# Sums of squares from ScalarE's accumulator in the second edge stage of a four-layer graph network

### Which function is being tuned?

```python
def _layernorm(x, axis=-1, eps=1e-05):
    m = jnp.mean(x, axis=axis, keepdims=True)
    v = jnp.var(x, axis=axis, keepdims=True)
    return (x - m) / jnp.sqrt(v + eps)

x = _layernorm(x + _L0_gnn_ref(x, edge_attr_48, src, dst, L0_gnn_eps), axis=-1)
x = _layernorm(x + _L1_gnn_ref(x, edge_weight, src, dst), axis=-1)
x = _layernorm(x + _L2_gnn_ref(x, edge_weight1, ...), axis=-1)   # relu, two matrices per edge type, segment_sum
x = _layernorm(x + _L3_gnn_ref(x, ...), axis=-1)                  # theta, phi, segment_max
```

### What does the change do?

ScalarE squares one row slot of 48 elements at a time, with the accumulator's output going to that slot's column of `u`. The root waits for this and no longer for VectorE. VectorE's three row sums of squares (`spread_of`) and their semaphores are gone.

```diff
-            s_cen, s_sq, s_var, s_std, s_ln = ({k: scope.sem(f"b_{n}{k}") for k in (2, 3, 4)} for n in ("cen", "sq", "var", "std", "ln"))
+            s_cen, s_sq, s_std, s_ln = ({k: scope.sem(f"b_{n}{k}") for k in (2, 3, 4)} for n in ("cen", "sq", "std", "ln"))
...
                     def square(k, i, s):
                         y, d, q = big[k]
                         act.wait_ge(s_cen[k], i * U + s + 1)
-                        nc.scalar.activation(q[:, :, :], d[:, :, :], ACT.Square).then_inc(s_sq[k], 1)
+                        for t in range(T):
+                            last = nc.scalar.activation(q[:, t, :], d[:, t, :], ACT.Square, accum_out=few[k][1][:, t:t + 1])
+                        last.then_inc(s_sq[k], 1)
 
                     def root(k, i, s):
                         m, u, r, std = few[k]
-                        act.wait_ge(s_var[k], i * U + s + 1)
+                        act.wait_ge(s_sq[k], i * U + s + 1)
                         nc.scalar.activation(std[:, :], u[:, :], ACT.Sqrt, bias=(eps100 if k == 2 else lneps)[:, :], scale=1.0 / F).then_inc(s_std[k], 1)
...
-                    def spread_of(k, i, s):
-                        y, d, q = big[k]
-                        m, u, r, std = few[k]
-                        dve.wait_ge(s_sq[k], i * U + s + 1)
-                        nc.vector.tensor_reduce(u[:, :], q[:, :, :], AX.X, ALU.add).then_inc(s_var[k], 1)
-
...
                         part(add_up, i, s, 1, end)
-                        part(lambda *at: spread_of(2, *at), i, s, 0, end)
                         part(highest, i, s, 1, end)
...
                         part(norm3, i, s, 2, end)
-                        part(lambda *at: spread_of(3, *at), i, s, 2, end)
-                        part(lambda *at: spread_of(4, *at), i, s, 3, end)
                         part(norm3_end, i, s, 2, end)
```

### Where does the old version spend its time?

The page is one execution under the profiler, slowest core; times in us unless marked ns, Lnnn a source line. Parts: engine busy times, 40 slices in busy tenths (PEclk is TensorE's granted clock), DMA queues, the critical chain, the costliest instruction groups (busy, mean ns, idle before and its releaser), DMA issues. The chain is left out here.

```text
span 4584.3 us, 60933 instructions
## 1 busy us (share of the span) xinstructions
PE 2588.0 (56%) x9482; PEld 1254.7 (27%) x9482; DVE 3073.2 (67%) x7991; ACT 1240.3 (27%) x3893; POOL 2640.5 (58%) x2544
## 2 busy tenths in 40 slices
PE   4710001777776788588998487562222203996665
PEld 2510000333332344344444222111111101333332
DVE  7989997888887688678888587332333245664333
ACT  0023332333232344344444222111000012441111
POOL 4657772555553677734444466574655612665776
PEclk9965555777777899899999799775555556995555
DMA  6547777999998755444433278333334233331111
GB/s 231 210 137 210 219 212 175 180 177 177 175 179 137 159 150 144 99 130 113 116 112 110 72 209 202 76 64 58 48 46 46 36 86 83 72 71 40 38 37 26
DMA packets 628668, 557.12 MB, mean 122 GB/s; under 512 B 379473, under 2 KB 548378, under 8 KB 623586
## 3 DMA queue, kind: packets, MB, share of 16 engines
q1 hardware_dynamic: 477862, 418.72, 34.3%
q0 software_dynamic: 90112, 95.44, 14.4%
q10 hardware_dynamic: 60612, 42.15, 4.6%
HBM read 271.76 MB, written 290.82 MB: 123 GB/s over the span
## 5 line engine op out<-in xcount | busy, mean ns | idle before, releaser
L1299 POOL DMA_INDIRECT out<-xob,ob x400 | 441.1, 1103 | 419.3 <-DVE xob L1411 313.5
L278 POOL DMA_INDIRECT gb<-nodes,ib x400 | 393.4, 984 | 350.5 <-ACT ib L858 251.3
L492 POOL DMA_INDIRECT xdst<-in_x,dstc x400 | 459.3, 1148 | 231.7 <-issue 141.3
L262 PE MATMUL bank<-ident,act 128*99 128x128 f32 x400 | 88.1, 359 | 661.5 <-DVE act L1002 579.5
L298 PE MATMUL bank<-chosen,rec 128*6 128x512 bf16 x1200 | 381.8, 485 | 0.9 <-DVE chosen L285 0.9
L278 POOL DMA_INDIRECT cgb<-layer,ib x160 | 175.6, 1098 | 252.9 <-ACT ib L2196 205.8
L1338 PE MATMUL bank<-hm,w 128*112 128x512 f32 x600 | 288.1, 617 | 0.0
L272 PE MATMUL bank<-ident,scan 99*128 99x99 f32 (+2 forms) x1120 | 199.4, 308 | 155.2 <-DVE scan L2009 101.5
L1355 PE MATMUL bank<-bxT,w 105*128 105x512 f32 x600 | 281.8, 606 | 8.6 <-ACT bxT L1242 8.4
L262 PEld LDWEIGHTS bank<-ident,act 128*99 128x99 f32 x400 | 67.1, 226 | 669.2 <-issue 669.1
L291 PE MATMUL bank<-l_chosen,l_rec 128*3 128x512 f32 x480 | 249.5, 669 | 0.3 <-DVE l_chosen L285 0.3
(11 more groups left out here) (295 smaller groups left out, 7012.7 us busy)
## 6 DMA issues: line engine op xcount, KB each, us to landing
nodes<-wt SPq DMA_DIRECT2D x40, 1286.2 KB
edges<-gb ACTq DMA_DIRECT2D x100, 194.0 KB
run_rows<-tb SPq DMA_DIRECT2D x100, 194.0 KB
upper_rows<-tb SPq DMA_DIRECT2D x100, 194.0 KB
xa<-upper_rows SPq DMA_DIRECT2D x100, 194.0 KB, 3.0
lsb<-edges SPq DMA_DIRECT2D x100, 194.0 KB
deep_sum<-zeros SPq DMA_DIRECT2D x20, 960.0 KB, 21.5
layer<-zeros SPq DMA_DIRECT2D x20, 960.0 KB, 25.1
```

What stands on the lines that cost most here:

```text
L262: last = nc.tensor.transpose(slot(dst_ps[0:w, :], t), rows_sb[:, t, c0:c0 + w], ident[:, :])
L278: yield nc.gpsimd.indirect_dma_start(out=dst[s][:, t, 0:width], out_offset=None, in_=table, in_offset=bass.IndirectOffsetOnAxis(ap=ib[s][: ...
L492: nc.gpsimd.indirect_dma_start(out=xdst[:, k * F:(k + 1) * F], out_offset=None, in_=a["x"], in_offset=bass.IndirectOffsetOnAxis(ap=dstc[:, ...
L1299: nc.gpsimd.indirect_dma_start(out=out, out_offset=bass.IndirectOffsetOnAxis(ap=ob[s][:, t:t + 1], axis=0), in_=xo[s][:, t, :], in_offset= ...
```

### What were the times without the change?

| what | value |
|---|---|
| median of 3 runs | 4579.31 us |
| the profiled execution's own time | 4586.14 us |
| its span | 4584.3 us |
| VectorE busy | 3073.2 us (67%) |
| TensorE busy | 2588.0 us (56%) |
| GpSimd busy | 2640.5 us (58%) |
| ScalarE busy | 1240.3 us (27%) |
| mean granted clock of TensorE | 0.739 |

### What was expected?

VectorE was taken to pace the second edge stage: the first root 1.9 us later, less 0.32 us for norm 2's sum, is 1.6 us per turn, 160 us over 100 tiles; likeliest 4735 us, range 4635 to 4835 us.

### Did it help?

Change in run time: +1.1%.

The changed kernel takes 4632.7 us (median of 6 runs, 4628.39 to 4637.57) against 4580.64 us for the kernel before on the same chip: ratio 1.0113, 95% interval 1.01 to 1.0126, or 52 us slower.

The account below looks back on a forecast made before the run.

Parts of the forecast that it names:

- VectorE sets the pace: Second edge stage: VectorE limits it, and waits for ScalarE 1.21 us after the last centred block, near each turn's end.
- The sum of norm 2: VectorE's sum between two scans: removing it shortens the turn by 0.32 us; its replacement slots hide behind the scans.
- Eight slots at 0.33 us are 2.64 us: ScalarE's 48-element squares of norms 3 and 4, ahead of the first root: 0.17 us each plus readout, likeliest 0.16.
- I shared that overlap of 0.10 us out over both instructions: ScalarE slot price: about 220 ns interpolated, 170 ns in a row, as two squares took 0.61 us and not 0.71.
- the readout, put at 0.16 us: Accumulator readout into its column, per ScalarE slot: between nothing and 186 ns, likeliest 160 ns.
- 1.6 us per turn: Turn of the second edge stage: first root 1.9 us later, less 0.32 us for the sum of norm 2.
- Over 100 tiles: Second edge stage: every tile pays the 1.6 us per turn, 160 us in all.
- The route to a faster kernel: ScalarE's eight slots take at most 0.8 us, readout free: about 4550 us; chance of faster by over 0.2%: 0.04.

### Why the prediction had the direction right and the size wrong

The main cause of the measured outcome: the change puts eight pairs of ScalarE instructions (a 48-element square and an accumulator readout) between VectorE's last centred block of a turn and the first root, and VectorE has nothing else to do until that root is there. The wait grew from 1.21 to 2.23 us, the saved sum of norm 2 gave back 0.32 us, and the median turn grew from 10.11 to 10.84 us (1.02 - 0.32 = 0.70). It was paid in full in 60 of the 100 turns, +45.6 us. In the first 40, where GpSimd's transfers had paced the kernel before at 10.8 us a turn, only 7 us came on top. With norm 4's slots merely moved ahead of norm 3's, the same instructions gave a turn of 10.11 us and a ratio of 1.0009 (1.0 to 1.0019) to the kernel before, so it is their place that costs and not their number.

Point by point:

- VectorE sets the pace, and the squares of norms 3 and 4 stand in its wait: right for the last 60 turns. VectorE lost 89 us of work and the kernel became 52 us slower.
- The sum of norm 2 shortens the turn by its 0.32 us, and its slots hide behind the scans: right, if a little less. With slots and accumulator for norm 2 alone the turn was 9.84 us, 0.27 us shorter, and the kernel 0.39% faster (ratio 0.9947 to 0.9975), 18 us.
- "Eight slots at 0.33 us are 2.64 us": wrong, they take 1.82 us, 0.227 us each. Two parts of it failed. Two wide squares in a row had taken 0.61 us where their durations add to 0.71; I shared that overlap of 0.10 us out over both instructions, but each successor starts 0.10 us early, so the slot is 0.135 us of queue and not 0.17. And the readout, put at 0.16 us, takes 0.09 us: its 187 ns overlap its neighbour in the same way. Splitting the squares without the accumulator measured the first (eight in 1.17 us); the difference to the full pair is the second.
- "1.6 us per turn": measured 0.73 us by the median of the turns, 0.78 by the mean of the last 60. With the right slots the same sum gives 0.03 + 1.82 + 0.38 us for the wait, 1.02 us more than before, and 0.70 us per turn.
- "Over 100 tiles": wrong, and this was the second failed step. In the first 40 turns GpSimd issues four gathers and four scatters per turn, each about 1 us with 0.3 us between them. In the kernel before a turn's eight came every 10.8 us, more than VectorE's turn of 10.2. GpSimd fell behind from 0.9 to 24.9 us, and VectorE gave that lead back in one wait of 38.9 us for the load of `xa`, which stood in the trace of before. After the change VectorE's turn was 10.9 us, GpSimd stayed 0.9 to 1.8 us behind, and the wait was 14.8 us. These 40 turns cost 7 us, the other 60 cost 45.6 us. With GpSimd's scatter cut to one of four slots in both kernels the change cost 72.5 us, as 100 turns at 0.73 us would. Of the two failed steps this one took the time out of the forecast's range: with the right 0.227 us a slot, which its range of 0.2 to 0.45 us allowed, 100 turns at 0.70 us give some 4650 us, against 4632.7 us measured and a lower end of 4635.
- The route to a faster kernel needed eight slots in 0.8 us. Even without any readout they take 1.17 us.

The wait behind the eight slots was the mechanism forecast, but a turn lost 0.73 us and not 1.6, and only 60 turns paid it in full: 0.73 us times 60 is 44 us (46 by the mean turn), and the 7 us of the first 40 turns make it 51 to 53. What stays open is what lengthens some of GpSimd's transfers from 1 us to as much as 1.96 us. Those over 1.2 us all overlap VectorE's two scans, but no run changed that alone.

The Trainium skill, page "ScalarE: Activation LUTs", section "What ACT_TABLE_LOAD costs", says that an ACTIVATE with immediate scale and bias takes 186 ns plus 0.833 ns per element and that ACTIVATEs in a row overlap by about 93 ns. The traces agree: 227 ns for 48 elements, and a start every 0.135 us. An estimate from the page's two figures is 226 - 93 = 133 ns a slot, where the prediction had 170; the larger part of its miss was the readout, 0.16 us where 0.09 was measured.

### What carries over to other kernels?

Before moving work to an idle engine, ask whether the busy engine has anything to do while the idle one works: a sum taken off between two scans shortens the turn, while inside a wait only the chain's length counts: what is added there is paid in full, less what it replaces (here eight slots of 1.82 us in all, where a square and its sum had held the first root back by 0.78). Put the work whose input is ready early ahead in the helper's queue. Price short instructions by the distance between starts, not by duration, and before multiplying by the number of turns look for one long wait in the stage that shows another engine to be pacing part of it.

### What did the runs show of the hardware?

An activation with an accumulator output runs as two instructions, ACTIVATE and ACTIVATION_READ_ACCUMULATOR (229 and 187 ns on average). In a row a pair takes 0.227 us of the queue, against 0.135 us for the ACTIVATE alone. One square of 192 elements takes about 0.25 us of the queue, and four pairs take 0.91 us for the same elements. From the start of the first root to VectorE's next instruction it is 0.38 to 0.46 us in the turns between 2200 and 2300 us of all seven kernels, where a root itself is 0.28 to 0.30 us. The load queue's next `xa` was consumed 15 us behind the start of the last gather in every kernel, as gathers, stores and load follow each other.
